# Gated cross-attention with routed experts: sums read from PSUM, the null product in pieces, the counts in another bank, three row loads on another queue

### What is the reference?

```python
# attention block, per sequence
q = layer_norm(layer_norm(x)) @ Wq ; k, v = split(context @ Wkv)
k, v = concat(null_k, k), concat(null_v, v)        # one more row each
att = layer_norm(softmax(scale * q @ k.T + mask) @ v @ Wout)
x = x + tanh(g_xattn) * att
# experts, top 1 of 8
h = x
probs = softmax(h_normalised @ Wr); e = argmax(probs)
y = gelu(h_normalised @ W1[e] + b1[e]) @ W2[e] + b2[e]
out = x + tanh(g_ffn) * max(probs) * y
```

### What does the change do?

Seven edits:

- The null product, one GpSimd operation over 128 x 2048, becomes four over 128 x 512: two after the second split of the query weights, two after the value weights are split. GpSimd's router constants are made after unit 2; ScalarE's split of the later key weights comes after unit 1's side work.
- The counts of unit 30 go to `ps_d` instead of `ps_a`, and VectorE's row positions and early counts move within units 30 and 31.
- The last group's moments are taken from PSUM, without the copy to SBUF, and half of its gain stands before the take of the next tile's turned rows.
- Tile (0, 1) has its hidden layer in `ps_s`.
- The last group's router work on TensorE, and ScalarE's part of it, stand inside the hidden layer of tile (0, 2) instead of behind it.
- The rows of tiles (0, 1) to (0, 3) are asked for on ScalarE's queue, and the weights of (0, 2) and (0, 3) no longer wait for the list on SyncE's.
- GpSimd's second power stands before its first send, and VectorE's last-group work is reordered.

```diff
 # SyncE
             weights(0, 1, reused=False)
-            sp.wait_ge(early_ready, 2)
-            for j in range(1, NB):
-                rows(0, j, reused=False, listed_rows=16 * GT * (NG - 1))
             for j in range(2, NB):
                 weights(0, j, reused=False)
+            sp.wait_ge(early_ready, 2)
             rows(1, 0)
 # GpSimd
-            pool.wait_ge(wq_in[1], 16)
-            make(pool.tensor_tensor(nk_prod, wq_raw..., over(nk_row[:, :], 1, KD * H), ALU.mult))
+            def null_product(part):
+                for k in range(KD):
+                    heads = slice(k * H + part * HP, k * H + (part + 1) * HP)
+                    make(pool.tensor_tensor(nk_prod[:, heads, :], wq_raw[:, k, ...], over(nk_row[:, :], 1, HP), ALU.mult))
+            pool.wait_ge(wq_low, 2 * KD)
+            null_product(0)
...
+            pool.wait_ge(wv_low, 2)
+            pool.wait_ge(wq_in[1], 16)
+            null_product(1)
...
             power(rstd_a, avar_ready, apow_done, NG)
+            power(rstd_h, hvar_ready, hpow_done, NG)
             send(0, 0)
-            power(rstd_h, hvar_ready, hpow_done, NG)
 # TensorE, unit 30
                 if n == UNITS - 2:
-                    pe.wait_ge(side_free, sides_before(n))
                     pe.wait_ge(onehot_ready, NG - 1)
-                    router_counts().then_inc(counted, 1)
+                    router_counts(ps_d).then_inc(counted, 1)
 # TensorE, first tiles
-            pe.wait_ge(acc_free, NG)
             hidden(0, 1)
...
-            hidden(0, 2)
-            turn_next(0, 2)
             pe.wait_ge(h2_ready, NG)
             turn_h2(ps_a, 0).then_inc(side_ps, 1)
             turn_h2(ps_d, 1).then_inc(h2_turned, 1)
-            outputs(0, 2, 0, 2)
+            hidden(0, 2, 0, FC // 2)
             ...
             router_logits().then_inc(tall_ps, 1)
-            outputs(0, 2, 2, FC // 2)
+            hidden(0, 2, FC // 2, 3 * FC // 4)
             turn_tall(ps_a, talls_before(UNITS) + 1).then_inc(side_ps, 1)
-            outputs(0, 2, FC // 2, FC)
-            hidden(0, 3, 0, 1)
+            hidden(0, 2, 3 * FC // 4, FC)
+            turn_next(0, 2)
+            outputs(0, 2, 0, FC // 4)
             ...
-            router_counts().then_inc(counted, 1)
-            hidden(0, 3, 1, FC)
+            router_counts(ps_a).then_inc(counted, 1)
+            outputs(0, 2, FC // 4, FC)
+            pe.wait_ge(acc_free, NG)
+            hidden(0, 3)
 # ScalarE
+            act.wait_ge(early_ready, 2)
+            first_rows = [act.value_load(row_i[0:1, j:j + 1], ...) for j in range(1, NB)]
+            act.wait_ge(listed, 16 * GT * (NG - 1))
+            for j in range(1, NB):
+                act.dma_start(xs_sb[j], rows_list[ds(first_rows[j - 1], P), :]).then_inc(xs_in[j], 16)
             tile(0, 1)
-            tile(0, 2, 0, FC - 2)
             act.wait_ge(side_ps, LATE_TASKS + 1)
             take_h2(0, ps_a).then_inc(side_free, 1)
-            tile(0, 2, FC - 2, FC)
+            tile(0, 2, 0, FC // 2)
             take_tall(ps_a, talls_before(UNITS) + 1)
             act.activation(warm[:, :], minus_half[:, 0:1], ACT.Exp)
             router_exp(NG)
+            tile(0, 2, FC // 2, FC)
 # VectorE, after the last unit
-            take_attention(last)
+            dve.wait_ge(acc_done, NG)
+            moments(last_attention)
+            attention_variances()
             norm_next(0, 0)
+            last_gain(0, GT // 2)
             take_next(0, 0)
-            attention_moments()
-            attention_variances()
-            times_gain()
+            last_gain(GT // 2, GT)
```

More of the change, by code:

```diff
@@ L401, in hidden_chunk @@
                 return (ps_a, ps_d)[f // 4][:, f % 4 * P:(f % 4 + 1) * P]
+            if isinstance(i, int) and i == 0 and j == 1:
+                return ps_s[:, f * P:(f + 1) * P]
             return ps_h[j % 2][:, f * P:(f + 1) * P]
@@ L417, in flamingo_layer @@
         N_ROWS, N_MASK, N_SMALL = 6, 2, 5
-        HEADS_MADE, NULLS_MADE, PRODUCT_MADE, FILLING_MADE, CONSTANTS_MADE = 8, 9, 10, 19, 31
+        HEADS_MADE, NULLS_MADE, PRODUCT_MADE, FILLING_MADE, CONSTANTS_MADE = 8, 9, 19, 22, 34
         HALF = INNER // 2
@@ L596, in _ @@
             pool.wait_ge(nk_in, 16)
-            pool.wait_ge(wq_in[1], 16)
-            make(pool.tensor_tensor(nk_prod, wq_raw.rearrange("p k (h d) -> p (k h) d", h=H),
-                                    over(nk_row[:, :], 1, KD * H), ALU.mult))
+            pool.wait_ge(wq_in[0], 16)
+            def null_product(part):
+                for k in range(KD):
+                    heads = slice(k * H + part * HP, k * H + (part + 1) * HP)
+                    make(pool.tensor_tensor(nk_prod[:, heads, :],
+                                            wq_raw[:, k, part * HALF:(part + 1) * HALF].rearrange("p (h d) -> p h d", d=DH),
+                                            over(nk_row[:, :], 1, HP), ALU.mult))
+            pool.wait_ge(wq_low, 2 * KD)
+            null_product(0)
             make(pool.memset(nv_diag[:, :, :], 0.0))
@@ L613, in _, with router_constants @@
                            channel_multiplier=0))
[L614 to L626, removed]
+            def router_constants():
+                make(pool.memset(ones_bf[:, :], 1.0))
+                make(pool.memset(before[:, :], 1.0))
+                make(pool.affine_select(out=before[:, :], in_=before[:, :], compare_op=ALU.is_ge, fill=0.0,
+                                        base=-1, pattern=[[1, P]], channel_multiplier=-1))
+                make(pool.iota(iota_i[:, :], [[1, NS]], base=0, channel_multiplier=0))
+                make(pool.memset(ones_e[:, :], 1.0))
+                make(pool.memset(same_row[:, :], 0.0))
+                rows = same_row[:, :].rearrange("p (b r) -> p b r", b=GT)
+                for b in range(GT):
+                    make(pool.affine_select(out=rows, in_=rows, compare_op=ALU.not_equal, fill=1.0, base=-b * ROWS_EACH,
+                                            pattern=[[0, GT], [-1, ROWS_EACH]], channel_multiplier=1))
+                make(pool.memset(keep_scan[:, :, :], 1.0))
+                make(pool.memset(keep_scan[:, :, 0:1], 0.0))
             def low_parts(raw, split, high, low, first):
@@ L674, in _ @@
                     low_parts(wk_raw, wk_split, wk_high, wk_low, 5)
+                    router_constants()
                 if n in STATS_AT:
@@ L746, in project_k @@
                     pe.wait_ge(k_ready, n)
+                if n == UNITS - 1:
+                    pe.wait_ge(counts_taken, 1)
                 if 0 < n <= Q_NULLS:
@@ L768, in project_q @@
                     pe.wait_ge(side_free, sides_before(n - 1))
-                if n == UNITS - 1:
-                    pe.wait_ge(counts_taken, 1)
                 for i, (w, t) in enumerate(PARTS):
@@ L917, in router_logits, with router_counts @@
                 return ins
-            def router_counts():
-                pe.matmul(ps_a[:, 0:GT * E], before[:, :], onehot[:, :, :], start=True, stop=True)
-                return pe.matmul(ps_a[:, GT * E:2 * GT * E], ones_bf[:, :],
+            def router_counts(bank):
+                pe.matmul(bank[:, 0:GT * E], before[:, :], onehot[:, :, :], start=True, stop=True)
+                return pe.matmul(bank[:, GT * E:2 * GT * E], ones_bf[:, :],
                                  onehot[:, :, :].rearrange("p t e -> p e t"), start=True, stop=True)
@@ L966, in side @@
                     pe.wait_ge(onehot_ready, g)
-                    ins = router_counts()
+                    ins = router_counts(ps_a)
                 ins.then_inc(side_ps, 1)
@@ L1261, in _ @@
                     high_wout()
-                    act.wait_ge(wk_in[1], 48)
-                    high_kv(wk_raw, wk_split, PIECES[2], wk_high)
                 if n == 2:
@@ L1284, in _ @@
                 side(n)
+                if n == 1:
+                    act.wait_ge(wk_in[1], 48)
+                    high_kv(wk_raw, wk_split, PIECES[2], wk_high)
                 if n == UNITS - 3:
@@ L1301, in _ @@
             take_null(NG - 1)
+            act.wait_ge(early_ready, 2)
+            first_rows = [act.value_load(row_i[0:1, j:j + 1], min_val=0, max_val=FILL) for j in range(1, NB)]
+            act.wait_ge(listed, 16 * GT * (NG - 1))
+            for j in range(1, NB):
+                act.dma_start(xs_sb[j], rows_list[ds(first_rows[j - 1], P), :]).then_inc(xs_in[j], 16)
             tile(0, 1)
-            tile(0, 2, 0, FC - 2)
             act.wait_ge(side_ps, LATE_TASKS + 1)
             take_h2(0, ps_a).then_inc(side_free, 1)
-            tile(0, 2, FC - 2, FC)
+            tile(0, 2, 0, FC // 2)
             take_tall(ps_a, talls_before(UNITS) + 1)
@@ L1605, in take_h2, with take_counts @@
                 dve.tensor_copy(h2T[:, 1, :], ps_d[:, :]).then_inc(h2_second, 1)
-            def take_counts(done, count, free):
+            def take_counts(done, count, free, bank):
                 dve.wait_ge(done, count)
```

(52 more changed lines are left out.)

### What did one profiled run look like?

One profiled execution on the slowest core, in us unless ns is written; L12 is line 12 of the kernel. 1 busy time (PEld: TensorE's weight loads), 2 busy tenths in 40 slices (PEclk: granted clock), 3 DMA queues, 4 the chain that ended last, 5 costly groups with the idle time before them and its releaser, 6 DMA issues.

```text
span 478.6 us, 10620 instructions
## 1 busy us (share of the span) xinstructions
PE 457.0 (95%) x3647; PEld 394.2 (82%) x3647; DVE 310.6 (65%) x895; ACT 231.1 (48%) x863; POOL 149.3 (31%) x163
## 2 busy tenths in 40 slices
PE   6699999999999999999999999898998999999994
PEld 5587888788878888888888877697897999999994
DVE  5878876667898686898588997977752322321221
ACT  3556646555655565565565465451441323323321
POOL 3665532134413226523125332242140101101101
PEclk9989999999999999999999999999998999999998
DMA  8933888767000001000001041067979999999960
GB/s 249 302 96 110 251 255 293 249 219 234 2 2 1 1 1 47 1 1 2 2 0 47 1 163 37 2 215 228 344 238 354 374 371 339 335 356 290 352 227 19
DMA packets 62468, 79.13 MB, mean 165 GB/s; under 512 B 6154, under 2 KB 54733, under 8 KB 62416
## 3 DMA queue, kind: packets, MB, share of 16 engines
q1 hardware_dynamic: 60592, 74.19, 47.5%
q0 software_dynamic: 1728, 4.23, 2.4%
q10 hardware_dynamic: 96, 0.04, 0.0%
HBM read 55.99 MB, written 22.99 MB: 165 GB/s over the span
## 4 chain that ended last, share of the span: by engine, by line
PE 81%; DVE 9%; DMA 3%; issue 2%; ACT 2%; POOL 1%; SPq 1%; DVEq 0%; POOLq 0%; ACTq 0%
PE ps_a L773 8%; PE ps_acc L993 8%; PE ps_acc L850 8%; PE ps_c L1003 7%; PE ps_s L993 7%; PE ps_b L1003 7%; PE ps_d L757 6%; PE ps_b L785 6%; PE ps_c L882 5%; PE ps_s L828 5%; PE ps_b L869 3%; PE ps_c L869 3%; PE ps_s L821 2%; DMA rows_list<-stage,pos_i 1%; DVE rowmax L1771 1%
## 5 line engine op out<-in xcount | busy, mean ns | idle before, releaser
L660 POOL TENSOR_TENSOR probs<-probs,recip 128x512 f32<-128x512 f32 x64 | 67.4, 1054 | 177.2 <-DVE recip L1794 177.1
L1194 ACT ACTIVATE probs<-ps_s,nmax 128x128 f32<-128x128 f32 x256 | 90.5, 366 | 66.2 <-DVE nmax L1780 66.2
L692 POOL DMA_INDIRECT out_dram<-y_sb,xs_sb x20 | 20.0, 1001 | 108.4 <-DVE y_sb L1853 96.2
L850 PE MATMUL ps_acc<-wout_split,oT 128*128 128x256 f32 x384 | 53.7, 289 | 0.0
L1194 ACT ACTIVATION_READ_ACCUMULATOR probs<-ps_s,nmax 128x1 f32 x256 | 52.4, 205 | 0.0
L773 PE MATMUL ps_a<-x_split,wq_split 128*128 128x512 f32 x192 | 50.3, 397 | 1.3 <-DVEq L1611 1.0
L1296 ACT ACTIVATE hT<-ps_acc,b_cur 128x128 f32<-128x128 f32 x80 | 22.8, 370 | 54.0 <-PE ps_acc L993 49.3
L1771 DVE TENSOR_REDUCE rowmax<-ps_s 128x4 f32<-128x512 f32 x64 | 43.9, 686 | 6.8 <-PE ps_s L828 4.1
L850 PEld LDWEIGHTS ps_acc<-wout_split,oT 128*128 128x128 f32 x384 | 47.9, 190 | 0.1
L1296 ACT ACTIVATE hT<-ps_s,b_cur 128x128 f32<-128x128 f32 x72 | 20.7, 368 | 44.4 <-PE ps_s L993 39.7
L757 PE MATMUL ps_d<-ctx_split,wk_split 128*128 128x512 f32 x160 | 41.7, 390 | 0.2 <-DVE wk_split L1399 0.2
(11 more groups left out here) (246 smaller groups left out, 789.1 us busy)
## 6 DMA issues: line engine op xcount, KB each, us to landing
w_sb<-in_L_ffn_W_dram SPq DMA_DIRECT2D x40, 1024.0 KB, 8.0
rows_list<-filling SPq DMA_DIRECT2D x8, 2210.0 KB, 9.8
xs_sb<-rows_list SPq DMA_DIRECT2D x21, 130.0 KB, 3.8
b_sb<-in_L_ffn_b_dram SPq DMA_DIRECT2D x20, 128.0 KB, 8.7
x_sb<-in_x_dram SPq DMA_DIRECT2D x4, 512.0 KB, 6.2
ctx_sb<-in_ctx_dram SPq DMA_DIRECT2D x4, 384.0 KB, 4.0
wq_raw<-in_L_xattn_Wq_dram SPq DMA_DIRECT2D x2, 512.0 KB, 6.6
wout_raw<-in_L_xattn_Wout_dram SPq DMA_DIRECT2D x1, 1024.0 KB, 11.0
```

The source lines that it names most:

```text
L660: pool.tensor_tensor(part, part, over(recip[:, half, :], 2, P), ALU.mult).then_inc(probs_ready, 1)
L850: ins = pe.matmul(ps_acc[:, b * D:(b + 1) * D], oT[:, o, b * P:(b + 1) * P], wout_split[:, w, hp, :], start=(hp == 0 and b % 2 == 0 and i ...
L1194: ins = act.activation(probs[n % 2][:, half * GT + b, :], ps_s[:, half * GP + b * P:half * GP + (b + 1) * P], ACT.Exp, bias=nmax[:, half, ...
```

### How fast was the old version?

| what | us |
|---|---|
| median of 3 runs (lowest, highest) | 478.25 (477.87, 478.86) |
| profiled execution: its own time, its span | 480.32, 478.6 |
| busy: TensorE, VectorE, ScalarE, GpSimd | 457.0, 310.6, 231.1, 149.3 |
| TensorE busy in 300 to 312, in 324 to 330, in 345 to 363 | 9.76, 4.51, 15.91 |
| TensorE's granted clock in 12 to 24, 24 to 30, 30 to 42 | 1.00, 0.72, 1.00 |
| TensorE waiting for the last row counts to be copied out of `ps_a` | 1.0 |

### What happened to the run time?

The kernel now needs 0.98% more time.

| what | before | after |
|---|---|---|
| median, us (runs) | 478.56 (4) | 483.66 (4) |
| lowest, highest, us | 477.87, 479.25 | 483.19, 484.25 |
| profiled execution: own time, span, us | 480.32, 478.6 | 483.33, 481.6 |
| busy, us: TensorE, VectorE, ScalarE, GpSimd | 457.0, 310.6, 231.1, 149.3 | 457.1, 308.3, 230.9, 149.2 |

The changed kernel takes 1.0098 times as long, with a 95% interval of 1.0068 to 1.0127: it is slower, by about 4.7 us by this ratio and by 5.1 us between the medians of the table. TensorE's busy time is the same within 0.1 us, so the 3.0 us by which the two profiled executions differ are waiting. Products that run slowly at a lower granted clock count as busy, and each of the two executions has its own such stretch: 24 to 30 us before, 328 to 334 us after.

The account below looks back on a forecast made before the run. TensorE was taken to bound the kernel, so only its waits and slow stretches pay. Minus 1.4, plus 1.3, plus 1.7 gave 1.6 us more, shaded to 1.0: 479.2 us, range 475.6 to 482.0.

Parts of the forecast that it names:

- The start: At the value weights: pieces start value projections about 1.6 us earlier, VectorE reaches next maxima about 1.4 earlier; minus 1.4 us.
- a shade: Sum of 1.6 us more lowered to 1.0 us, since the granted clock of 0.72 behind the first wait may rise.
- The rows: At the rows of tile (0, 1): load among weights takes 3.8 us, not 2.10; less VectorE slack, plus 1.3 us.
- The router part: Last group's sums needed sooner, about 1 us of wait; ScalarE's two table switches, another 0.7 us; plus 1.7 us.
- Units 30 and 31: The 1.0 us wait for the counts goes, but VectorE limits these units and sheds nothing before the last scatter: 0.
- The case for faster: Clock doesn't fall at 24 to 30, 1.5 us more, and weights don't slow rows: 476.5 us; faster by over 0.2% 0.36.

Follow-up runs that it names:

- the start's part alone: Kernel before with only the null product in four pieces, router and later constants moved later, later key weights' split after unit 1's side work: 477.61 us, 0.9964 times.

### Why was the prediction wrong?

The main cause of the measured outcome is that the rows of tile (0, 1) wait behind weights that are already in flight. With the rows asked for on ScalarE's queue while SyncE had the 2 MB of tile (0, 2)'s weights under way, their load took 5.31 us instead of 2.10. TensorE waited 4.75 us for them instead of 0.74, and then ran the hidden layer in 5.47 instead of 3.81 us, at a granted clock of 0.50 from 328 to 334 us. That one part alone, put on the kernel before, made it 1.016 times as long (486.27 us). With that part alone taken out of the changed kernel, and the rows asked for on SyncE's queue ahead of the weights again, the time was 479.53 us, 1.0009 times that of before.

Point by point:

- **The start, forecast at minus 1.4 us, all of it from waits: near in size, but made up otherwise.** In pieces the null product held VectorE's small operation for 0.61 us instead of 2.67, and TensorE's wait for the value weights fell from 2.99 to 0.94 us. The Trainium skill ("SBUF — State Buffer", Who interferes with whom) states that a VectorE operation with two inputs in SBUF and a GpSimd operation that reads SBUF exclude each other for the whole of the instruction. The trace agrees: nmax ended at 20.87 us, the one long product at 20.85 us. With the start's part alone the kernel took 0.9964 times as long (0.9945 to 0.9984), which is 1.7 us less. Yet little of what the waits gave was left. The kernel that changes only the rows' part has the old start, and its profiled execution was granted 1.00 in 24 to 30 us. Against it the pieces gained 1.6 us at the scores of unit 2, but only 0.5 us at those of unit 30, since at 69.7 us TensorE now waits 0.81 us for GpSimd. The rest is most likely the clock, which the sum had left to a shade. Executions of the kernel before with a mean granted clock of 0.990 or less took 479.6 to 481.5 us, those at 0.996 or more 476.9 to 478.0 us; of the 32 executions run beside the experiments 14 were of the first kind, and of the ten with the start's part alone none. That the shorter wait is what keeps the clock up is not shown: a wait of 3.0 us at this place was followed by 0.72 in one profiled execution and by 1.00 in another.
- **The rows, forecast at plus 1.3 us: this step failed.** The step priced the load at 3.8 us, the median of loads among weights, and so the loss at 1.7 us less a little slack of VectorE. That weights under way would lengthen the load was right; the size was not. The rows' part costs 4.3 us in the whole kernel (1.0098 against 1.0009 times the kernel before with this part alone undone), and 4.7 us at the hidden layer of tile (1, 1) in the profiled executions (366.54 against 361.82 us). Two terms were mis-sized. First, the load took 3.2 us longer and not 1.7. The median of 3.8 us came mostly from the later tiles, whose rows SyncE asks for on the weights' own queue, just ahead of a tile's weights; here the rows came after 2 MB already asked for, and for 3.3 us no packet of theirs was moved at all, where with nothing in flight the first came after 1.0 us. Second, the sum had no term for the clock behind this wait, though it had seen the clock fall behind the first one. With TensorE kept busy through the wait, the same layer took 3.81 instead of 5.47 us, so this term is 1.7 us.
- **The router part, forecast at plus 1.7 us: right in sign, smaller.** The sum had 1 us of wait for the last group's sums and 0.7 us for two table switches of ScalarE. With the rows' part undone, the changed kernel led the kernel before by 1.20 us at the hidden layer of (0, 1), and by 0.07 us at that of (1, 1). So the stretch between costs 1.1 us more. TensorE now waits 0.44 us to turn the next rows, behind VectorE's output work, where it had not waited, and its weight loads wait 0.53 us instead of 0.17 for the last group's normalised sums. None of its waits there is put down to ScalarE, so the 0.7 us that the sum gave to the two table switches is not seen; the rest of the 1.1 us was not taken apart.
- **Units 30 and 31, forecast at zero: nearly right, at plus 0.5 us.** The step was that a wait of 1.0 us goes, but that VectorE limits these units. The 1.0 us wait for the counts went, and the last unit's scores started 2.9 us earlier (304.8 against 307.8). But a new wait of 0.96 us, for VectorE's correction of the output, stands at 307.7 us, and the scatter that the rows need was asked for only 0.95 us earlier. From the scores of unit 30 to that scatter it was 19.78 us in the kernel before and 20.28 us in the changed one. VectorE, busy for 11.2 of the 12 us from 300 to 312 us, bounds that stretch. The moved position scan took 1.10 us instead of 0.24, and an early count 0.89 instead of 0.17, each beside a scaling of probabilities on GpSimd that had just begun (at 304.77 and 311.32 us, 1.04 and 1.07 us long). In the kernel before, such scalings had lengthened two other operations, to 0.83 and 1.07 us, which now take 0.58 and 0.19 us: the move changed which operations are held.
- **The range, up to 482.0 us, was too narrow on the slow side.** The forecast direction, slower, came true through the rows alone: without their part the kernel is level with the one before (1.0009). But with the sum of 1.6 us shaded to 1.0 us and the rows' term at 1.3 us, the sum could not reach 483.66 us. The case for faster doesn't follow from its own terms either: minus 1.4, minus 1.5 and plus 1.7 us give 477.0 us, and not 476.5.

That the weights and not the queue were to blame is shown by two runs. With only the weights of (0, 3) held back until the rows had landed, the load still took 5.93 us (484.38 us in all), with those of (0, 2) in flight. With both held back, the load on the same queue of ScalarE took 2.15 us, and the time fell to 479.96 us. The Trainium skill ("DMA: Bandwidth & Descriptors", Issuing engines are not separate DMA queues) states that transfers of all issuing engines run on the same 16 DMA engines and interleave. The trace agrees in part: the two queues did share the engines from 326.8 us on (72.8% and 35.3% of their time, taken over 326.8 to 328.7 us), but before that the queue that came second got nothing for 3.3 us, of which about 1.0 us also passes with nothing else in flight.

Why the first packet waits so long is not settled. The runs show that the long wait needs weights in flight, and not what holds the packet back, such as packets already taken up or the reads behind them. No run separates these.

### What carries over to other kernels?

A small load on the critical path must be asked for before large ones, or the large ones must be held until it has landed; here another engine's queue didn't let it pass what was in flight. Price a wait of TensorE together with the granted clock behind it: here 4 us of added wait came with 1.7 us of slower products. And when a bundle of edits is slower, time its parts alone: here one part was worth minus 1.7 us, and another cost 4.3. Compare profiles with care: one execution of the kernel before had lost 1.0 us to the clock at a place where another with the same start lost nothing.

### What did the runs show of the hardware that was not expected?

- A load of 130 KB on ScalarE's queue, asked for while SyncE's queue had weights moving at about 370 GB/s, had no packet moved for 3.3 us in the changed kernel, and such loads landed after 5.31 to 6.2 us in four kernels. With no other transfer in flight it landed after 2.15 us.
- A small VectorE operation was stretched by a GpSimd one late in the kernel too: a scan of 40 numbers per partition took 0.24 us in one place and 1.10 us beside a GpSimd product of 128 x 512, and a subtraction of 8 numbers per partition 0.17 and 0.89 us.
- A wait of only 1.85 us, with the granted clock down to 0.80 in 324 to 330 us, was followed by a layer of 5.16 us. In another kernel with a wait of 1.37 us at the same place the layer took 3.81 us at 1.00. And after a wait of 3.0 us at the start, two profiled executions of the same start were granted 0.72 and 1.00.
